# Attention and FFN kernel: another order of the last batch's residual, its row additions and the turned sums in the FFN's first stretch

## The chip, the cores and the metric

One core of one Trainium2 chip. The metric is device microseconds of one execution. The profile gives the times of single instructions in microseconds from the start of its span.

## The reference, cut

A residual cross-attention and a residual gated FFN over x of 4 batches of 512 rows and 512 columns, all in float32. The last batch's path through these lines is what the change reorders.

```python
delta = rs * (ctx @ Wo.T + bo)                               # out projection of the attention
x = x + layernorm(delta) * ln_gamma + ln_beta                # the residual: first root
h = fwht(layernorm(x) * SU_ug) / SCALE                       # second root, signs, Hadamard rotation
up, gate = h @ W_up.T * s_up, h @ W_gate.T * s_gate          # 2048 columns each
h = fwht(silu(gate) * up * SU_dp) / SCALE
x = x + h @ W_down.T * s_down                                # the rows that the FFN adds
```

## The kernel before

**Stages.** The first 927 us are attention. Batches 0 to 2 are finished there up to their rotated, normalised rows (`xs`). The last batch (`LAST`, 3) goes through its residual inside the first stretch of the FFN, from 927 to about 1048 us. Then come the remaining groups of FFN columns, up to the end.

**Units.** The first stretch computes the first 256 of the 2048 columns in eight units `u`, two for each batch. TensorE (PE) does `gate_up(u)`: 12 matmuls into the bank `up`, 12 into `gp` (each float32 product is three products of rounded parts, over four chunks). ScalarE (ACT) does the silu of `gp`. VectorE (DVE) multiplies it with `up` into `hf` (L1811, semaphore `hf_done`). ACT rounds that to the high part of `hs` (L1704), DVE subtracts for the low part (L1814). PE then does `down(u)`, 12 matmuls into four banks `yp`. Behind each second unit, DVE adds the four banks to the batch's rows, four instructions of 128x512 (`accumulate`, L1769, semaphore `y_read`). The next batch's `down` waits for these, since it writes the same banks.

**The last batch's residual** stands between the units, with two banks of its own (`up[1]`, `gp[1]`): `out_proj` (four bank fills on PE, L140); per fill one evacuation `ff_d` on DVE (L324) and its statistics (L328); the first root on ACT (L273), which needs another function table (`ACT_TABLE_LOAD`); the scaled sum into `ff_xt` (L355) and its statistics; the second root; the normalised rows `ff_xn` (L366); 16 transposes on PE (L402), four to a bank; the signs on ACT (L278, `ff_xT`); two additions of 128x1024 on DVE (L373, `butterfly`, semaphore `fly`); the rotation on PE (L424 and L425, two matmuls a bank); the high part on ACT (L292, `rotated_hi`), the low part on DVE (L384, `rotated_lo`, semaphore `xs_lo`). Units 6 and 7 take that batch as their input.

**Sums for the later groups.** From group 1 on, two batches and two chunks of columns are multiplied as a two by two block product of seven products (`products(n, w)`, six matmuls each, w = 1 gate, w = 0 up). They need sums of weight blocks (`Sums.add`, four DVE instructions of 128x256, L1470 to L1475, split by ACT L1479 and DVE L1483) and of the batches' rotated rows (`Turned.add(k)`, k = 0 to 7, DVE instructions of 128x1024, L1526, split by ACT L1530 and DVE L1534). `turned[0]` serves batches 0 and 1, `turned[1]` batches 2 and 3. The seven products are combined by three DVE additions (`ff_kept`, L1832, semaphore `summed`); product 4 of each seven waits for the first two of these, because it overwrites a bank that they read.

**What sets the order.** Each engine runs its own list, written out by hand: `unit(u)` and `beside(u)` on ACT and DVE, the calls in a row at L1980 to L2011 on PE. Semaphores alone tie the lists together. SP's queue stores and reloads the rows of the batches (L1627 to L1643).

## Time and profile before

| | us |
|---|---|
| median of the runs | 1443.54 |
| lowest run | 1441.85 |
| the profiled execution | 1444.08 |
| its span, first to last instruction | 1442.3 |
| PE busy in the span | 1414.6 (98%) |
| DVE busy | 1108.7 (77%) |
| ACT busy | 813.2 (56%) |
| mean granted TensorE clock, of full speed | 0.998 |

A timeline row is a run of like instructions: its start, its length, engine, line, what it writes and reads, the count, and in brackets how long the engine sat idle before it and which instruction ended the wait. Successive rows of PE overlap by the pipeline, so a row's length is longer than the distance to the next.

### The profile page before, as it was taken

How to read it: one execution, taken by the hardware profiler on the slowest of the kernel's cores; microseconds unless marked ns; L12 is line 12 of the kernel's file. 1: busy time of each engine (PE TensorE's matmuls, PEld its weight loads, DVE VectorE, ACT ScalarE, POOL GpSimd, SP SyncE). 2: the span in 40 equal slices, each digit the busy share in tenths (PEclk: the TensorE clock that was granted, in tenths of full speed). 3: DMA queues.
4: the chain of work that ended last, by engine and by line, in shares of the span. 5: the costliest groups of instructions: out<-in, count | busy, mean ns of one | idle time of the engine just before them, and what ended most of it. 6: DMA issues, size and time to landing. Idle time of an engine off the chain costs nothing. (4 is left out here: it accounts for less than half of the span.)

```text
span 1442.3 us, 25135 instructions
## 1 busy us (share of the span) xinstructions
PE 1414.6 (98%) x10354; PEld 956.7 (66%) x10354; DVE 1108.7 (77%) x1659; ACT 813.2 (56%) x1021; POOL 90.1 (6%) x129
## 2 busy tenths in 40 slices
PE   9999999999999999999999999998999999999999
PEld 7886333787333688333689333486788888888887
DVE  7684999885999895899885799887865566655655
ACT  4345999435999535899635799634442333323331
POOL 1010000100000100000100000110010010100100
PEclk9999999999999999999999999999999999999999
DMA  8553000636000425000424600262345454354544
GB/s 264 143 209 152 9 10 10 190 95 240 28 10 10 147 97 189 27 17 10 141 74 173 247 12 14 59 264 103 146 147 189 167 206 167 146 190 176 207 158 175
DMA packets 54994, 180.91 MB, mean 125 GB/s; under 512 B 11249, under 2 KB 25841, under 8 KB 42721
## 3 DMA queue, kind: packets, MB, share of 16 engines
q1 hardware_dynamic: 39760, 116.08, 22.3%
q0 software_dynamic: 15120, 63.23, 12.9%
q8 instruction: 82, 1.34, 0.4%
q14 instruction: 32, 0.25, 0.1%
HBM read 111.97 MB, written 67.31 MB: 124 GB/s over the span
## 5 line engine op out<-in xcount | busy, mean ns | idle before, releaser
L1007 ACT ACTIVATE cx_probs<-cx_sc,proj_mbias 128x1024 f32<-128x1024 f32 (+1 forms) x416 | 442.8, 1113 | 49.9 <-PE cx_sc L1287 28.6
L1153 DVE TENSOR_SCALAR cx_probs<-cx_probs 128x1024 f32<-128x1024 f32 (+1 forms) x416 | 269.6, 683 | 52.1 <-ACT cx_probs L1007 50.1
L1119 DVE TENSOR_TENSOR cx_padd<-cx_probs,cx_probs 128x1024 f32<-128x1024 f32 x192 | 233.6, 1217 | 0.9
L1287 PEld LDWEIGHTS cx_sc<-cx_q,cx_kt 32*128 32x128 f32 (+1 forms) x2496 | 104.4, 180 | 192.8 <-ACT cx_probs L1007 173.0
L1310 PE MATMUL cx_acc<-cx_probs,cx_vt 128*32 128x512 f32 (+1 forms) x1664 | 219.0, 598 | 3.7 <-DVE cx_probs L1153 3.7
L1287 PE MATMUL cx_sc<-cx_q,cx_kt 32*128 32x512 f32 (+1 forms) x2496 | 207.7, 426 | 10.1 <-ACT cx_probs L1007 6.9
L140 PE MATMUL ff_yp<-hand_wds,ff_held 128*128 128x512 f32 x624 | 143.7, 389 | 0.1
L140 PEld LDWEIGHTS ff_yp<-hand_wds,ff_held 128*128 128x128 f32 x624 | 117.1, 188 | 24.8 <-DVE ff_kept L1832 0.5
L1769 DVE TENSOR_TENSOR ff_x<-ff_yp,ff_x 128x512 f32<-128x512 f32 x120 | 80.4, 688 | 58.4 <-PE ff_yp L140 57.7
L1322 PE MATMUL cx_tot<-cx_padd,cx_ones 128*32 128x256 f32 x1536 | 120.8, 390 | 0.0
L951 ACT ACTIVATE cx_kt<-cx_sc,proj_bk 128x256 fp32r<-128x256 f32 (+1 forms) x96 | 44.1, 478 | 70.2 <-PE cx_sc L140 69.8
L1310 PEld LDWEIGHTS cx_acc<-cx_probs,cx_vt 128*32 128x32 f32 (+1 forms) x1664 | 51.3, 110 | 47.7 <-DVE cx_probs L1153 8.9
L1322 PEld LDWEIGHTS cx_tot<-cx_padd,cx_ones 128*32 128x32 f32 x1536 | 31.8, 108 | 71.5 <-issue 48.1
L1714 ACT ACTIVATE ff_kept<-ff_gp 128x512 f32<-128x512 f32 x42 | 25.1, 598 | 91.9 <-PE ff_gp L140 91.9
L140 PEld LDWEIGHTS cx_sc<-proj_cs_even,proj_wk 128*128 128x128 f32 x576 | 70.4, 192 | 2.3 <-issue 1.7
L140 PE MATMUL cx_sc<-proj_cs_even,proj_wk 128*128 128x256 f32 x576 | 71.7, 284 | 0.0
L979 ACT ACTIVATE cx_vt<-cx_sc 128x512 f32<-128x512 f32 (+1 forms) x52 | 30.6, 595 | 72.6 <-PE cx_sc L140 72.6
L140 PE MATMUL cx_sc<-proj_wv,proj_cs_even 128*128 128x512 f32 x288 | 68.2, 392 | 1.0 <-DVE cx_kt L1104 1.0
L140 PE MATMUL ff_gp<-ff_t_t,ff_a 128*128 128x512 f32 x252 | 63.9, 389 | 0.0
L140 PEld LDWEIGHTS cx_sc<-proj_wv,proj_cs_even 128*128 128x128 f32 x288 | 53.2, 188 | 11.9 <-DVE proj_wv L632 1.2
L1832 DVE TENSOR_TENSOR ff_kept<-ff_yp,ff_kept 128x512 f32<-128x512 f32 x28 | 19.2, 687 | 51.8 <-PE ff_yp L140 51.8
L1104 DVE SCALAR_TENSOR_TENSOR cx_kt<-cx_sc,proj_bk,cx_kt 128x256 fp32r<-128x256 f32 (+1 forms) x96 | 43.3, 483 | 14.8 <-ACT cx_kt L951 14.8
(298 smaller groups left out, 2077.0 us busy)
## 6 DMA issues: line engine op xcount, KB each, us to landing
ff_x<-scr_x SPq DMA_DIRECT2D x30, 1024.0 KB, 5.0
scr_x<-ff_x SPq DMA_DIRECT2D x28, 1024.0 KB, 4.8
proj_raw<-in_ctxT SPq DMA_DIRECT2D x20, 512.0 KB, 6.0
hand_wds<-scr_wd POOLq DMA_DIRECT2D x7, 1024.0 KB, 10.0
scr_q<-cx_q SPq DMA_DIRECT2D x3, 2048.0 KB, 6.3
cx_wo<-scr_wo POOLq DMA_DIRECT2D x3, 2048.0 KB, 13.4
scr_xs<-cx_xs POOLq DMA_DIRECT2D x3, 2048.0 KB, 7.9
cx_q<-scr_q SPq DMA_DIRECT2D x3, 1536.0 KB, 10.5
```

The source lines that it names most:

```text
L140: last = nc.tensor.matmul(out, stationary(a, c), moving(z, c), start=first and n == 0, stop=final and n == len(parts) - 1, skip_group_chec ...
L951: nc.scalar.activation(kt[:, 0, c, t0:t0 + w], kv[c][:, 0:w], ACT.Identity, bias=bk[:, c:c + 1]).then_inc(k_hi, 1)
L979: nc.scalar.activation(vt[0:n, t], kv[t - FROM[p]][0:n], ACT.Copy).then_inc(v_out, 1)
L1007: nc.scalar.activation(prob(N)[0:r], bank_of(n)[0:r], ACT.Exp, bias=mbias[0:r, b, t:t + 1], scale=SCALE).then_inc(exp_done, 1)
L1104: nc.vector.scalar_tensor_tensor(kt[:, 1, c, t0:t0 + w], kv[c][:, 0:w], bk[:, c:c + 1], kt[:, 0, c, t0:t0 + w].bitcast(F32), ALU.add, ALU. ...
L1119: nc.vector.tensor_tensor(padd[z][(g * QP + j) % 2][:], prob(2 * i + z)[:], prob(2 * i + 2 + z)[:], ALU.add).then_inc(added[z], 1)
L1153: nc.vector.tensor_scalar(prob(N)[0:r], prob(N)[0:r], LOW, HIGH, ALU.max, ALU.min).then_inc(clip_done, 1)
L1287: last = nc.tensor.matmul(bank_of(2 * i + h // 2)[0:r, h % 2], kt[own, z, c, t * P:t * P + r], q[own, y, c], start=n == 0, stop=n == 2)
L1310: last = nc.tensor.matmul(acc[h * HD:(h + 1) * HD], vt[0:r, t, (4 * c + h) * HD:(4 * c + h + 1) * HD], prob(N + h // 2)[0:r, h % 2], start ...
L1322: last = nc.tensor.matmul(tot[h * HD:(h + 1) * HD, cols], ones[:], padd[h // 2][(g * QP + j) % 2][:, h % 2, cols], start=j == 0 and half = ...
L1714: nc.scalar.activation(kept[k][:], part_banks[w][Sums.BANK[product]][:], ACT.Copy).then_inc(copied, 1)
L1769: nc.vector.tensor_tensor(rows_tile(s)[:, j], bank[:], rows_tile(s)[:, j], ALU.add).then_inc(y_read, 1)
```

## The change

On PE the transposes of the first two banks move into the middle of `gate_up(5)`, between its `up` and its `gp`; those of the other two go between the halves of `gp`. The rotation moves ahead of `down(5)`. Two of PE's waits on `y_read` ask for fewer rows. On ACT the second root moves from behind unit 3 to between the silu and the rounding of unit 4; the signs go ahead of the silu of unit 5; the splits are dealt out anew. On DVE the additions of batch 0's rows go one by one between the evacuations of the out projection; the additions of batch 1's rows stand behind the rounding of unit 4; those of batch 2 stand in unit 5; the last batch's four are taken in the order 2, 3, 0, 1; `Turned.add(6)` and `(7)` move from unit 3 to units 5 and 6. No instruction's work is changed. The diff, cut:

```diff
-    def first_moments(self, nc, dve, r, b, rows=False):
+    def first_moments(self, nc, dve, r, b, rows=None):
         for j in range(ST):
             if rows:
                 self.add_beta(nc, dve, r, b, j)
             self.delta(nc, dve, r, b, j)
+            if rows:
+                rows(j)
...
             @block.scalar
                     elif u == 2:
                         chain.root(nc, act, LAST, 0)
-                    elif u == 3:
-                        chain.root(nc, act, LAST, 1)
                     elif u == 5:
-                        chain.signs(nc, act, room, LAST)
+                        chain.rotated_hi(nc, act, room, LAST, range(2))
                         sums.split_hi(nc, act, 1, 1)
-                        chain.rotated_hi(nc, act, room, LAST)
+                        chain.rotated_hi(nc, act, room, LAST, range(2, HC))
                         act.wait_ge(last_out, 16)
                         act.wait_ge(chain.xn_done, B * ST)
-                        for n in Turned.SPLIT[1:]:
+                        for n in Turned.SPLIT[1:-1]:
                             turned[0].split_hi(nc, act, n)
+                    elif u == 6:
+                        turned[0].split_hi(nc, act, Turned.SPLIT[-1])
                         sums.split_hi(nc, act, 1, 0)
                 def unit(u):
+                    if u == 5:
+                        chain.signs(nc, act, room, LAST)
...
+                    if u == 4:
+                        chain.root(nc, act, LAST, 1)
...
             @block.vector
-                    for j in range(ST):
+                    for j in tiles or ((2, 3, 0, 1) if s == LAST else range(ST)):
...
                     elif u == 2:
-                        chain.first_moments(nc, dve, room, LAST, rows=True)
+                        chain.first_moments(nc, dve, room, LAST, rows=lambda j: accumulate(0, (j,)))
                         chain.scaled(nc, dve, room, LAST)
                     elif u == 3:
                         chain.residual_sum(nc, dve, room, LAST)
                         chain.residual_moments(nc, dve, room, LAST)
-                        dve.wait_ge(gate_done, 2 * GC)
-                        for k in range(6, 8):
-                            turned[0].add(nc, dve, k)
...
                     elif u == 5:
                         sums.add(nc, dve, 1, 1)
-                        chain.butterfly(nc, dve, room, LAST)
+                        chain.rotated_lo(nc, dve, room, LAST, range(2))
                         turned[0].split_lo(nc, dve, 1)
+                        chain.rotated_lo(nc, dve, room, LAST, range(2, HC))
                         sums.add(nc, dve, 1, 0)
-                        chain.rotated_lo(nc, dve, room, LAST)
                         sums.split_lo(nc, dve, 1, 1)
-                        for n in Turned.SPLIT[1:]:
-                            turned[0].split_lo(nc, dve, n)
+                        accumulate(2)
+                        dve.wait_ge(gate_done, 2 * GC)
+                        turned[0].add(nc, dve, 6)
                 def unit(u):
+                    if u == 5:
+                        chain.butterfly(nc, dve, room, LAST)
...
+                    if u == 4:
+                        beside(u)
                     dve.wait_ge(h_hi, u + 1)
...
                     if u == 4:
-                        beside(u)
-                    if u % GC == 0 and u:
-                        accumulate(u // GC - 1)
-                    if u and u != 4:
+                        accumulate(1)
+                    if u in (1, 2, 3, 5):
                         beside(u)
                     if u == 6:
+                        turned[0].add(nc, dve, 7)
+                        for n in Turned.SPLIT[1:]:
+                            turned[0].split_lo(nc, dve, n)
+                    if u == 7:
                         sums.split_lo(nc, dve, 1, 0)
...
             @block.tensor
+                    split_product(nc, up[buffer(u)][:], lambda t, c: ugs[:, 0, t, c, own], lambda t, c: xs[b][:, t, c])
+                    if u == 5:
+                        chain.transposes(nc, pe, room, LAST, range(2))
+                    split_product(nc, gp[buffer(u)][:], lambda t, c: ugs[:, 1, t, c, own], lambda t, c: xs[b][:, t, c],
+                                  chunks=2)
+                    if u == 5:
+                        chain.transposes(nc, pe, room, LAST, range(2, HC))
+                    split_product(nc, gp[buffer(u)][:], lambda t, c: ugs[:, 1, t, c + 2, own], lambda t, c: xs[b][:, t, c + 2],
+                                  chunks=2, first=False, resumed=True).then_inc(gate_done, 1)
...
-                            pe.wait_ge(y_read, rows(n - 1, 6 if n else 7) if n < SU - 1 else rows(n - 2, 6))
+                            pe.wait_ge(y_read, rows(n - 1, 6 if n else 5) if n < SU - 1 else rows(n - 2, 6))
                         if product == 2 and w == 0 and n == 0:
-                            pe.wait_ge(y_read, B * ST)
+                            pe.wait_ge(y_read, B * ST - 2)
...
                 gate_up(5)
-                chain.transposes(nc, pe, room, LAST, range(2))
                 down(4)
-                chain.transposes(nc, pe, room, LAST, range(2, HC))
+                chain.rotation(nc, pe, room, LAST)
                 down(5)
-                chain.rotation(nc, pe, room, LAST)
                 gate_up(6)
```

DVE around unit 4, before: the end of the second statistics (L97), the two last turned sums (L1526 into `ff_t_over`), unit 4's product `ff_hf` and the low part of `ff_hs`, the steps behind the second root (L104 to L112), the normalised rows `ff_xn`.

```order
L97 TENSOR_TENSOR all_parts<-all_parts 128x4
L1526 TENSOR_TENSOR ff_t_over<-hand_xs_55,ff_t_whole_12906 128x1024
L1526 TENSOR_TENSOR ff_t_over<-ff_t_over,hand_xs_55 128x1024
L1811 SCALAR_TENSOR_TENSOR ff_hf_12871<-ff_up,hand_scale,ff_silu_12869 128x512
L1814 TENSOR_TENSOR ff_hs_12873<-ff_hf_12871,ff_hs_12873 128x512
L104 RECIPROCAL all_parts<-all_parts 128x4
L106 TENSOR_TENSOR all_parts<-all_parts 128x4
L108 TENSOR_TENSOR all_parts<-all_parts 128x4
L110 TENSOR_SCALAR all_parts<-all_parts 128x4
L112 TENSOR_TENSOR all_parts<-all_parts 128x4
L366 TENSOR_SCALAR ff_xn<-ff_xt,all_parts 128x512 x4
L1526 TENSOR_TENSOR ff_t_whole_12910<-ff_xs 128x1024
```

The same place in the changed kernel:

```order
L97 TENSOR_TENSOR all_parts<-all_parts 128x4
L1817 SCALAR_TENSOR_TENSOR ff_hf_12871<-ff_up,hand_scale,ff_silu_12869 128x512
L104 RECIPROCAL all_parts<-all_parts 128x4
L106 TENSOR_TENSOR all_parts<-all_parts 128x4
L108 TENSOR_TENSOR all_parts<-all_parts 128x4
L110 TENSOR_SCALAR all_parts<-all_parts 128x4
L112 TENSOR_TENSOR all_parts<-all_parts 128x4
L368 TENSOR_SCALAR ff_xn<-ff_xt,all_parts 128x512 x4
L1528 TENSOR_TENSOR ff_t_whole_12910<-ff_xs 128x1024
L1822 TENSOR_TENSOR ff_hs_12873<-ff_hf_12871,ff_hs_12873 128x512
L1775 TENSOR_TENSOR ff_x_1<-ff_yp,ff_x_1 128x512 x4
L375 TENSOR_TENSOR ff_xR<-ff_xT 128x1024 x2
```

Unit 4's product now follows the statistics at once, the root's steps and the normalised rows follow it, and the low part of `ff_hs`, batch 1's rows (`ff_x_1`) and the two additions of the rotation (`ff_xR`) come behind them.

ACT around the second root, before: the table load and the root (L273), the load and the silus of units 4 and 5 with their roundings, the signs `ff_xT`.

```order
L273 ACT_TABLE_LOAD
L273 ACTIVATE all_parts<-all_parts 128x4
L1701 ACT_TABLE_LOAD
L1701 ACTIVATE ff_silu_12869<-ff_gp,hand_scale 128x512
L1704 ACTIVATE ff_hs_12873<-ff_hf_12871 128x512
L1701 ACTIVATE ff_silu_12870<-ff_gp,hand_scale 128x512
L1704 ACTIVATE ff_hs_12874<-ff_hf_12872 128x512
L278 ACTIVATE ff_xT<-ff_up,all_su 128x512
L278 ACTIVATE ff_xT<-ff_gp,all_su 128x512
L278 ACTIVATE ff_xT<-ff_up,all_su 128x512
L278 ACTIVATE ff_xT<-ff_gp,all_su 128x512
```

The same place in the changed kernel:

```order
L1705 ACTIVATE ff_silu_12869<-ff_gp,hand_scale 128x512
L273 ACT_TABLE_LOAD
L273 ACTIVATE all_parts<-all_parts 128x4
L1710 ACTIVATE ff_hs_12873<-ff_hf_12871 128x512
L278 ACTIVATE ff_xT<-ff_up,all_su 128x512
L278 ACTIVATE ff_xT<-ff_gp,all_su 128x512
L278 ACTIVATE ff_xT<-ff_up,all_su 128x512
L278 ACTIVATE ff_xT<-ff_gp,all_su 128x512
L1705 ACT_TABLE_LOAD
L1705 ACTIVATE ff_silu_12870<-ff_gp,hand_scale 128x512
L1710 ACTIVATE ff_hs_12874<-ff_hf_12872 128x512
```

The silu of unit 4 now stands ahead of the load for the root, and the four signs stand ahead of the load and the silu of unit 5.

DVE in units 6 and 7, before: the products, batch 2's rows (`ff_x_0`), the split of the second weight sums (`ff_a`), the turned sums of batches 2 and 3 (`ff_t_whole_12911`), the first two additions `ff_kept`.

```order
L1811 SCALAR_TENSOR_TENSOR ff_hf_12871<-ff_up,hand_scale,ff_silu_12869 128x512
L1814 TENSOR_TENSOR ff_hs_12873<-ff_hf_12871,ff_hs_12873 128x512
L1769 TENSOR_TENSOR ff_x_0<-ff_yp,ff_x_0 128x512 x4
L1483 TENSOR_TENSOR ff_a<-ff_a_whole,ff_a 128x1792
L1811 SCALAR_TENSOR_TENSOR ff_hf_12872<-ff_up,hand_scale,ff_silu_12870 128x512
L1814 TENSOR_TENSOR ff_hs_12874<-ff_hf_12872,ff_hs_12874 128x512
L1526 TENSOR_TENSOR ff_t_whole_12911<-ff_xs 128x1024 x2
L1526 TENSOR_TENSOR ff_t_whole_12911<-ff_t_whole_12911,ff_t_whole_12910 128x1024
L1526 TENSOR_TENSOR ff_t_whole_12911<-ff_t_whole_12911 128x1024
L1832 TENSOR_TENSOR ff_kept_12895<-ff_up,ff_kept_12895 128x512
L1832 TENSOR_TENSOR ff_kept_12896<-ff_up,ff_kept_12896 128x512
```

The same place in the changed kernel, from the last turned sum of batches 0 and 1 on:

```order
L1528 TENSOR_TENSOR ff_t_over<-ff_t_over,hand_xs_55 128x1024
L1536 TENSOR_TENSOR ff_t_t_12904<-ff_t_whole_12906,ff_t_t_12903 128x1024 x2
L1536 TENSOR_TENSOR hand_xs_56<-ff_t_over,hand_xs_56 128x1024
L1817 SCALAR_TENSOR_TENSOR ff_hf_12872<-ff_up,hand_scale,ff_silu_12870 128x512
L1822 TENSOR_TENSOR ff_hs_12874<-ff_hf_12872,ff_hs_12874 128x512
L1485 TENSOR_TENSOR ff_a<-ff_a_whole,ff_a 128x1792
L1528 TENSOR_TENSOR ff_t_whole_12911<-ff_xs 128x1024 x2
L1528 TENSOR_TENSOR ff_t_whole_12911<-ff_t_whole_12911,ff_t_whole_12910 128x1024
L1528 TENSOR_TENSOR ff_t_whole_12911<-ff_t_whole_12911 128x1024
L1842 TENSOR_TENSOR ff_kept_12895<-ff_up,ff_kept_12895 128x512
L1842 TENSOR_TENSOR ff_kept_12896<-ff_up,ff_kept_12896 128x512
```

Batch 2's rows have gone from here to unit 5; a turned sum and three splits of 128x1024 have come in ahead of unit 7's product, and the split of `ff_a` has moved behind it.

## Rows read from the trace of the kernel before

**Rows 1.** Windows: length, then busy us (count) of PE, PEld, DVE, ACT, POOL.

```profile
973.80:1048.20 74.40, 69.17 (x292) 52.60 (x291) 60.37 (x88) 33.62 (x47) 0.55 (x1) 1.00 0.32 119
1048.20:1404.00 355.80, 355.80 (x1571) 294.74 (x1570) 217.78 (x322) 122.54 (x178) 37.06 (x54) 1.00 0.49 178
```

**Rows 2.** Timeline of PE, the first stretch of the FFN: start, length, idle before.

```profile
973.85 2.88 PE L140 MATMUL ff_yp<-hand_wds,ff_hs 128*128 128x512 f32 x12
978.04 3.06 PE L140 MATMUL ff_up<-ff_xs,hand_ugs 128*128 128x512 f32 x12 [1.30 <-DVE ff_hf L1811]
980.93 2.89 PE L140 MATMUL ff_gp<-ff_xs,hand_ugs 128*128 128x512 f32 x12
983.66 0.60 PE L402 MATMUL ff_up<-all_ident,ff_xn 128*128 128x128 f32 x4
984.09 0.60 PE L402 MATMUL ff_gp<-all_ident,ff_xn 128*128 128x128 f32 x4
985.79 3.04 PE L140 MATMUL ff_yp<-hand_wds,ff_hs 128*128 128x512 f32 x12 [1.10 <-DVE ff_x L1769]
...
993.02 1.12 PE L424 MATMUL ff_up<-ff_xR,all_had 128*128 128x512 f32 x2 [0.58 <-DVE ff_xR L373]
...
999.13 1.02 PE L425 MATMUL ff_gp<-ff_xR,all_had 128*128 128x512 f32 x2
1001.57 3.01 PE L140 MATMUL ff_up<-ff_xs,hand_ugs 128*128 128x512 f32 x12 [1.41 <-DVE ff_xs L384]
...
1012.65 3.06 PE L140 MATMUL ff_yp<-hand_wds,ff_hs 128*128 128x512 f32 x12
...
1029.92 1.66 PE L140 MATMUL ff_yp<-ff_t_t,ff_a 128*128 128x512 f32 x6 [0.62 <-DVE ff_x L1769]
```

**Rows 3.** Timeline of ACT, the second root and the signs.

```profile
974.96 0.21 ACT L273 ACTIVATE all_parts<-all_parts 128x4 f32<-128x4 f32 x1 [5.38 <-DVE all_parts L97]
975.18 1.28 ACT L1701 ACT_TABLE_LOAD   x1
976.47 0.69 ACT L1701 ACTIVATE ff_silu<-ff_gp,hand_scale 128x512 f32<-128x512 f32 x1
...
989.30 0.69 ACT L278 ACTIVATE ff_xT<-ff_up,all_su 128x512 f32<-128x512 f32 x1 [1.09 <-PE ff_up L402]
```

**Rows 4.** Timeline of DVE, the last batch's residual, then the turned sums.

```profile
960.45 0.75 DVE L324 SCALAR_TENSOR_TENSOR ff_d<-ff_gp,all_rs,all_bo 128x512 f32<-128x512 f32 x1 [0.78 <-PE ff_gp L140]
...
966.86 0.75 DVE L1811 SCALAR_TENSOR_TENSOR ff_hf<-ff_up,hand_scale,ff_silu 128x512 f32<-128x512 f32 x1
...
974.84 1.22 DVE L1526 TENSOR_TENSOR ff_t_over<-hand_xs,ff_t_whole 128x1024 f32<-128x1024 f32 x1
...
977.24 0.74 DVE L1811 SCALAR_TENSOR_TENSOR ff_hf<-ff_up,hand_scale,ff_silu 128x512 f32<-128x512 f32 x1
978.68 0.69 DVE L1814 TENSOR_TENSOR ff_hs<-ff_hf,ff_hs 128x512 fp32r<-128x512 f32 x1 [0.70 <-ACT ff_hs L1704]
979.29 0.17 DVE L104 RECIPROCAL all_parts<-all_parts 128x4 f32<-128x4 f32 x1
...
980.29 1.91 DVE L366 TENSOR_SCALAR ff_xn<-ff_xt,all_parts 128x512 f32<-128x512 f32 x4
...
983.26 2.47 DVE L1769 TENSOR_TENSOR ff_x<-ff_yp,ff_x 128x512 f32<-128x512 f32 x4
...
990.61 2.36 DVE L373 TENSOR_TENSOR ff_xR<-ff_xT 128x1024 f32<-128x1024 f32 x2 [1.23 <-ACT ff_xT L278]
...
994.02 0.42 DVE L1470 TENSOR_TENSOR ff_a_whole<-ff_a_whole 128x256 f32<-128x256 f32 x1
...
1001.43 2.01 DVE L1483 TENSOR_TENSOR ff_a<-ff_a_whole,ff_a 128x1792 fp32r<-128x1792 f32 x1
...
1022.54 0.69 DVE L1832 TENSOR_TENSOR ff_kept<-ff_up,ff_kept 128x512 f32<-128x512 f32 x1 [0.67 <-PE ff_up L140]
```

**Rows 5.** Timeline of SP's queue: the load of batch 2's rows.

```profile
975.46 0.32 SPq L1627 DMA_DIRECT2D ff_x<-scr_x  x1
```

More of the change, by code:

```diff
@@ L285, in butterfly_hi, with rotated_hi @@
             nc.scalar.activation(r.fs[:, 0, c], r.xR[:, c], ACT.Copy).then_inc(self.fly_hi, 1)
-    def rotated_hi(self, nc, act, r, b):
-        for c in range(HC):
+    def rotated_hi(self, nc, act, r, b, chunks=range(HC)):
+        for c in chunks:
             act.wait_ge(self.rot_done, b * HC + c + 1)
@@ L379, in butterfly_lo, with rotated_lo @@
             nc.vector.tensor_tensor(r.fs[:, 1, c], r.xR[:, c], r.fs[:, 0, c].bitcast(F32), ALU.subtract).then_inc(self.fly_lo, 1)
-    def rotated_lo(self, nc, dve, r, b):
-        for c in range(HC):
+    def rotated_lo(self, nc, dve, r, b, chunks=range(HC)):
+        for c in chunks:
             dve.wait_ge(self.xs_hi, b * HC + c + 1)
@@ L1754, in _, with accumulate @@
             def _(dve):
-                def accumulate(s):
+                def accumulate(s, tiles=None):
                     b = BATCHES[s]
@@ L1920, in gate_up @@
                     at_least(pe, hf_done, u if 2 < u < UN - 1 else u - 1)
-                    for w, acc in ((0, up), (1, gp)):
-                        last = split_product(nc, acc[buffer(u)][:], lambda t, c: ugs[:, w, t, c, i * P:(i + 1) * P],
-                                             lambda t, c: xs[b][:, t, c])
-                    last.then_inc(gate_done, 1)
+                    own = slice(i * P, (i + 1) * P)
+                    split_product(nc, up[buffer(u)][:], lambda t, c: ugs[:, 0, t, c, own], lambda t, c: xs[b][:, t, c])
[7 more added lines that the diff above has]
+                                  chunks=2, first=False, resumed=True).then_inc(gate_done, 1)
                 def down(u):
```

## Prediction

> **What bounds the kernel now.** I read the clock and the windows first, then PE's timeline of the first stretch, then DVE and ACT at the places where PE waits. The reader is to see three things. First, PE sets the end: between 1048.2 and 1404 us it is busy for 355.80 of 355.80 us, so whatever ends earlier before 1048.2 ends earlier at the end, and nothing else does. Second, what can be won is small: between 973.8 and 1048.2 PE is busy 69.17 of 74.40 us, so 5.23 us idle [rows 1]. Third, five waits make nearly all of it: 1.30 for unit 4's product on DVE, 1.10 for the row additions of batch 1, 0.58 for the rotation's additions, 1.41 for the last low part of the rotated rows, 0.62 for the last batch's row additions [rows 2]. Together 5.01.
>
> A wait costs more than its printed idle. A fill of 12 matmuls at full pace moves PE on by 2.73 (980.93 to 983.66) though its row is 2.88 long, so about 0.15 of each row's end overlaps the next; and a fill after a wait moves PE on by 2.89 (978.04 to 980.93), 0.16 more [rows 2]. With some 0.3 for each, the five are 5.01 + 5 x 0.3 = 6.5 us. The fill at 1012.65 is 3.06 long instead of 2.88 and shows no printed wait [rows 2]: another 0.2, for the row additions of batch 2. In all 6.7 us.
>
> **The change part by part**, in the trace's clock; a date with no row is worked out from the dates in front of it. Instructions of 128x512 on DVE follow each other at 0.60 (four in 2.47, one is 0.69), those of 128x1024 at 1.14 (two in 2.36, one is 1.22) [rows 4].
>
> *Row additions between the bank fills.* Batch 0's four additions go behind the four evacuations. The first three lie in gaps where DVE waits for PE (0.78 ahead of the evacuation at 960.45); the fourth lies behind that evacuation, where no gap is, so all that follows is 0.60 later. Unit 3's product moves from 966.86 to 967.46 and ends at 968.21 [rows 4]. PE wants it when `down(2)` ends; `down(3)` starts at 973.85, and `gate_up(4)` in front of it has two fills of 2.72, so 968.41. Cover 0.2 us; if it is gone, each 0.1 costs 0.1. SP stores batch 0's rows later, but its next step waits for the last batch's sum anyway, which comes behind unit 3's product; batch 2's rows are loaded from 976 instead of 975.46 [rows 5] and wanted at 998.7, so nothing waits.
>
> *Second root.* The statistics ended at 974.92 (the root at 974.96 waits for them) [rows 3]; now 975.52. The two turned sums ahead of unit 4's product, 974.84 to 977.24 [rows 4], are gone from here, so the product runs from 975.44 to 976.19. PE wants it at 973.85 + 2.72 = 976.57. The silu for it starts when PE has ended the gate fill, 974.1, because no table load stands before it (before: 975.18 to 976.46, [rows 3]); it ends at 974.8. The wait of 1.30 goes. The load for the root runs 974.8 to 976.1, the root to 976.3, the steps behind it take 1.00 (979.29 to 980.29) and the four normalised rows 1.91 [rows 4]: 979.24. The transposes, now behind the `up` fill of `gate_up(5)`, are wanted at 976.57 + 2.72 = 979.29. Cover 0.05: the tightest of all. If it is late by x, the price is x plus up to 0.16 for the restart.
>
> *Transposes, signs, rotation's additions.* PE: two banks at 0.43 each (983.66 to 984.09) [rows 2], half a gate fill, two banks, half a fill: `down(4)` is wanted at 979.29 + 4 x 0.43 + 2.72 = 983.73. ACT does the first two signs by 981.2 at 0.69 [rows 3], before PE wants those banks again at 981.51; the last two by 983.5. DVE between: one turned sum to 980.3, the low part to 980.9, batch 1's additions to 983.37. So the wait of 1.10 goes, with 0.36 to spare. The two additions of the rotation run 983.5 to 985.86 [rows 4]; the rotation is wanted at 983.73 + 2.72 = 986.45: the 0.58 goes. The load for unit 5's silu, 1.28, lies beside them (983.5 to 984.8, silu to 985.5); DVE is free for its product at 985.8.
>
> *Rotation before `down(5)`.* Eight row pairs take 993.02 to 999.13 plus one, 0.87 each [rows 2], 1.73 for a bank. The third bank, wanted at 989.9, needs the low part of the first. On DVE unit 5's product starts at 985.8, its low part 1.44 later (977.24 to 978.68), then four weight sums of 0.42 with small gaps, 1.67 [rows 4]: 989.5, and the low part ends at 990.1. A new wait of 0.2, with restart 0.4. The last low part ends at 995.3; `gate_up(6)` now follows `down(5)` at 993.7 + 2.72 = 996.4: the 1.41 goes.
>
> *Units 6 and 7 and the products.* PE runs `gate_up(6)`, `gate_up(7)` and `down(6)` without a wait: products(0, 1) start at 996.4 + 5 x 2.72 = 1010.0, where before they started at 1012.65 + 2.89 = 1015.54 [rows 2]. DVE's list cannot follow as fast. Unit 6's product is tied to the silu of PE's fill, 1002.9; its low part is done at 1004.9; then one turned sum and three splits of 1.14 (1009.4), unit 7's product and low part (1.44 + 0.60, 1011.5), the split of the weight sums of 2.01 at 1001.43 [rows 4] (1013.4), four turned sums at 1.14 and a small gap (1018.1), and the two additions that product 4 waits for, done at 1018.1 + 0.60 + 0.69 = 1019.4. Product 4 is the seventh: wanted at 1010.0 + 6 x 1.36 = 1018.2 (six matmuls are half a fill). Before, the second addition ended at 1022.54 + 0.69 = 1023.23 [rows 4], ahead of its product. So a new wait of 1.2 us, with restart 1.35. This is the one large term that goes against the change; queued behind the late additions are only the third addition and ACT's silus, which nobody wants so early.
>
> *Order 2, 3, 0, 1.* Product 5 of the next seven writes bank 2. DVE reads it first now, 0.8 us after `down(7)`, while product 1 takes 1.36: the 0.62 goes. Behind it I put 0.3 for two small waits (products 4 and 7 later on), as DVE comes 1 us later against PE than before.
>
> *The sum.* 6.7 - 0.4 - 1.35 - 0.3 = 4.65 us saved. On the profiled execution 1444.08 - 4.65 = 1439.4; on the median of the runs, 0.54 lower, 1438.9. I take 1439.1.
>
> **One rule against the trace.** After the second load the silu starts at 976.47, where the load that began at 975.18 has ended after 1.28 [rows 3]: a load costs its own length and no more. The Trainium skill, page "ScalarE: Activation LUTs", section "What ACT_TABLE_LOAD costs", states some 1.38 us of draining behind each load, 2.66 us in all. By that rule the normalised rows would come 1.38 later and the sum would be near that of rival (a) below; the trace does not agree, and the sum keeps 1.28.
>
> **The rivals.** (a) *A table load holds ACT for about twice its row, 2 x 1.28, where it now stands between two dependent steps.* Then the normalised rows come 1.28 later and PE waits 1.28 - 0.05 + 0.16 = 1.4 ahead of the transposes; unit 5's silu comes another 1.28 late, of which 0.3 is covered, and the rotation's third bank waits 1.0 more: 4.65 - 2.4 = 2.25 saved, 1441.8. For: the cover of the transposes is only 0.05. Against: the silu at 976.47, right behind its load [rows 3]. The Trainium skill's rule above speaks for this rival. (b) *DVE is late all along*: the 0.05 and the 0.2 do not hold, and product 4 waits 2 us instead of 1.2, as it would if DVE's 16.5 us from 1002.9 to 1019.4 took 5% more. It takes back 1.5 to 3 us: about 1441.6. For: on my dates DVE idles less than 3 us between 995 and 1019. Against: all its durations come from rows of the same instructions. (c) *No wait at product 4*, because PE comes later or DVE's splits overlap more: 4.65 + 1.35 = 6.0 saved, 1438.0 or a little less. (d) *The change does not do what it says*: the waits only change their names, and `products` start at 1015.5 as before: 1443.5. Against: each removed wait has its own cover above. (e) *Slower*: one queue, DVE between unit 6's product and the second `ff_kept` addition, becomes the bound of the stretch. From 1002.9 its work would have to run 1.2 + 4.65 = 5.9 us later than I worked out, 22.4 us instead of 16.5, before the gain is gone; at 24 us the time is 1445.5. It would take instructions a third longer than their rows; nothing in the trace shows such.
>
> **How the numbers follow.** Forecast 0.66 with its own range 1437.8 to 1440.8 (covers and small waits by 0.8 us, and runs that differ by a us); (a) 0.05, (b) 0.13, (c) 0.10, (d) 0.03, (e) 0.03. From 1435.8 to 1443.2 lie the forecast, (a), (b) and (c); the upper end takes in that the runs of before lie between 1441.85 and 1444.08, the lower end the whole 6.7 won on the lowest run, 1435.2, nearly. 2%, about what a measurement of this kernel can tell from no change, is 29 us: no case comes near it. Faster 0.01, same 0.98, slower 0.01.
>
> **What would show it.** In the changed profile: PE's windows from the start of the FFN's first stretch to its row tiles shorter by 4 to 5 us, with the part behind as long as before; no wait for `ff_hf`, for `ff_x` or for the last `ff_xs`; a wait of about 1 us before the last `up` fill of the first seven products, released by `ff_kept`; the signs on ACT between the root and a load. Wrong would be: a wait of PE ahead of the transposes above 0.5 us (a), one at `gate_up(4)` (b), none at product 4 (c), or products(0, 1) that start later than 1012.

## The result and the profile after

| | before | changed |
|---|---|---|
| median of the runs, us | 1445.71 (7 runs; 1443.54 of the first three) | 1438.61 (7 runs, 1437.80 to 1440.04) |
| profiled execution, us | 1444.08 | 1438.35 |
| its span, us | 1442.3 | 1436.4 |
| first FFN matmul to first `ff_held` matmul, us | 120.74 | 116.19 |

The ratio of the runs is 0.9956, with a 95% interval of 0.9945 to 0.9967: the same by the bound of 2%, and faster by an amount whose interval does not reach zero. One run of before, 1997.49 us, is among the seven but not in the ratio; the median of the other six is 1444.67. The forecast was 1439.1 us, 4.65 us saved. Median against median the runs are thus some 6 us apart, and the profiled executions 5.7.

First the page of the changed kernel: the span, and busy time with its share and count for each engine.

```profile
span 1436.4 us, 25138 instructions
...
PE 1411.4 (98%) x10354; PEld 956.8 (67%) x10354; DVE 1108.1 (77%) x1659; ACT 813.2 (57%) x1021; POOL 90.1 (6%) x129
```

The counts are those of before's work: nothing was removed. PE is busy 1411.4 us where it was 1414.6, so not only idle time went; the windows put 0.91 of the 3.2 into the stretch that the change reorders and the rest ahead of it. Next the windows of both kernels, before first, from the first FFN matmul to the first one that reads `ff_held` (where [rows 1] end their first window), and from there to the end of the span. Columns as in [rows 1]; the last three figures of a row are the mean granted clock of TensorE as a share of full speed, the busy share of the DMA engines, and the GB/s that they moved.

```profile
927.46:1048.20 120.74, 115.51 (x495) 90.94 (x495) 100.31 (x153) 47.55 (x66) 10.20 (x15) 1.00 0.46 170
1048.20:1442.30 394.10, 390.81 (x1723) 323.04 (x1721) 237.30 (x351) 129.64 (x189) 37.06 (x54) 1.00 0.48 176
```

```profile
926.14:1042.33 116.19, 114.60 (x494) 91.08 (x495) 100.10 (x154) 47.52 (x66) 10.19 (x15) 1.00 0.49 177
1042.33:1436.40 394.07, 390.78 (x1723) 323.12 (x1721) 237.42 (x351) 129.65 (x189) 37.05 (x54) 1.00 0.49 176
```

Two things are to be seen. Behind the stretch the two kernels take 394.10 and 394.07: what is won ahead of it stays won, nothing is given back. And the stretch is 4.55 shorter, of which 3.64 is idle time (120.74 - 115.51 = 5.23 before, 116.19 - 114.60 = 1.59 after) and 0.91 is busy time. That 0.91 is the longer fills behind a wait, which the prediction had counted as restart and overlap. The remaining 1.3 us of the spans lies ahead of 927 us, in code that the change leaves alone; a section below takes it up.

PE's timeline of the changed kernel, the rows that answer to [rows 2]:

```profile
972.53 2.88 PE L140 MATMUL ff_yp<-hand_wds,ff_hs 128*128 128x512 f32 x12
975.25 2.88 PE L140 MATMUL ff_up<-ff_xs,hand_ugs 128*128 128x512 f32 x12
977.97 0.64 PE L404 MATMUL ff_up<-all_ident,ff_xn 128*128 128x128 f32 x4
...
982.52 2.89 PE L140 MATMUL ff_yp<-hand_wds,ff_hs 128*128 128x512 f32 x12
985.25 1.02 PE L426 MATMUL ff_up<-ff_xR,all_had 128*128 128x512 f32 x2
...
988.87 1.13 PE L426 MATMUL ff_up<-ff_xR,all_had 128*128 128x512 f32 x2
...
995.14 2.88 PE L140 MATMUL ff_up<-ff_xs,hand_ugs 128*128 128x512 f32 x12
...
1008.74 1.52 PE L140 MATMUL ff_up<-hand_xs,ff_a 128*128 128x512 f32 x6
...
1015.54 1.52 PE L140 MATMUL ff_gp<-hand_xs,ff_a 128*128 128x512 f32 x6
1018.19 1.61 PE L140 MATMUL ff_up<-hand_xs,ff_a 128*128 128x512 f32 x6 [1.13 <-DVE ff_kept L1842]
1019.64 2.88 PE L140 MATMUL ff_yp<-hand_wds,ff_hs 128*128 128x512 f32 x12
...
1030.61 1.65 PE L140 MATMUL ff_gp<-hand_xs,ff_a 128*128 128x512 f32 x6
...
1038.17 1.61 PE L140 MATMUL ff_up<-ff_t_t,ff_a 128*128 128x512 f32 x6 [0.44 <-ACT ff_kept L1720]
...
1042.33 7.87 PE L140 MATMUL ff_yp<-hand_wds,ff_held 128*128 128x512 f32 x34
```

The FFN begins 1.32 us earlier here, so a date of before stands 1.32 lower. Of the five waits of [rows 2] none is left: `gate_up(5)` starts at 975.25 straight behind `down(3)`, `down(4)` at 982.52 straight behind the last half of `gp`, and so on to products(0, 1) at 1008.74. Three new ones stand there: the third rotation bank at 988.87 (0.18 behind its pace, no idle time printed), product 4 at 1018.19 with 1.13, and product 7 of products(1, 1), the fifth in order, at 1038.17 with 0.44 (0.21 before). The row at 1030.61, product 4 of the second seven, starts 0.09 late without a printed wait. ACT, as [rows 3]:

```profile
972.73 0.69 ACT L1705 ACTIVATE ff_silu<-ff_gp,hand_scale 128x512 f32<-128x512 f32 x1 [5.22 <-PE ff_gp L140]
973.44 1.28 ACT L273 ACT_TABLE_LOAD   x1
974.73 0.20 ACT L273 ACTIVATE all_parts<-all_parts 128x4 f32<-128x4 f32 x1
...
981.49 0.69 ACT L278 ACTIVATE ff_xT<-ff_gp,all_su 128x512 f32<-128x512 f32 x1
982.20 1.28 ACT L1705 ACT_TABLE_LOAD   x1
983.49 0.69 ACT L1705 ACTIVATE ff_silu<-ff_gp,hand_scale 128x512 f32<-128x512 f32 x1
```

The silu of unit 4 runs ahead of the load, and both loads cost their row: the root starts 0.01 behind the first, the silu of unit 5 0.01 behind the second. DVE, as [rows 4]:

```profile
974.08 0.75 DVE L1817 SCALAR_TENSOR_TENSOR ff_hf<-ff_up,hand_scale,ff_silu 128x512 f32<-128x512 f32 x1
...
975.98 1.92 DVE L368 TENSOR_SCALAR ff_xn<-ff_xt,all_parts 128x512 f32<-128x512 f32 x4
...
979.55 2.48 DVE L1775 TENSOR_TENSOR ff_x<-ff_yp,ff_x 128x512 f32<-128x512 f32 x4
982.21 2.36 DVE L375 TENSOR_TENSOR ff_xR<-ff_xT 128x1024 f32<-128x1024 f32 x2 [0.18 <-ACT ff_xT L278]
...
1001.51 0.75 DVE L1817 SCALAR_TENSOR_TENSOR ff_hf<-ff_up,hand_scale,ff_silu 128x512 f32<-128x512 f32 x1 [0.53 <-ACT ff_silu L1705]
...
1009.55 0.69 DVE L1822 TENSOR_TENSOR ff_hs<-ff_hf,ff_hs 128x512 fp32r<-128x512 f32 x1 [0.70 <-ACT ff_hs L1710]
1010.16 2.02 DVE L1485 TENSOR_TENSOR ff_a<-ff_a_whole,ff_a 128x1792 fp32r<-128x1792 f32 x1
1012.10 2.35 DVE L1528 TENSOR_TENSOR ff_t_whole<-ff_xs 128x1024 f32<-128x1024 f32 x2
...
1016.76 1.28 DVE L1842 TENSOR_TENSOR ff_kept<-ff_up,ff_kept 128x512 f32<-128x512 f32 x2
```

Unit 4's product runs at 974.08 and not behind two turned sums. Batch 1's additions end at 982.03, 0.49 ahead of `down(4)`, and those of the rotation at 984.57, 0.68 ahead of the rotation, so the waits of 1.10 and 0.58 have no cause left. The second half of the list is the price of that: from unit 6's product at 1001.51 on, DVE idles only ahead of the two low parts, 0.70 each, and its `ff_kept` additions end at 1016.76 + 1.28 = 1018.04, when product 4 had been due at 1016.90.

### The profile page after: what moved, and what is told of

It is laid out like the page before. It is cut to its first block and busy times, and to the rows that moved or that the text cites. A ratio compares the mean times of both kernels' runs of the same rounds, so it can differ in the third digit from the quotient of the medians.

```text
span 1436.4 us, 25138 instructions
## 1 busy us (share of the span) xinstructions
PE 1411.4 (98%) x10354; PEld 956.8 (67%) x10354; DVE 1108.1 (77%) x1659; ACT 813.2 (57%) x1021; POOL 90.1 (6%) x129
## 3 DMA queue, kind: packets, MB, share of 16 engines
q1 hardware_dynamic: 39760, 116.08, 22.4%
```

## Experiments

Each kernel is the changed one with one edit, unless it says otherwise. "Stretch" is from the first FFN matmul to the first that reads `ff_held`, on PE's timeline; a forecast of it needs no knowledge of what the attention does. Each variant has one profile, unless it says otherwise; two profiles of one kernel differ by up to 0.12 us in the stretch, so smaller differences are not read. No run undoes alone the edits against the waits of 1.10 and 0.58; for those the DVE dates above are the evidence.

**The two kernels again.** The kernel before was profiled twice more, on two chips, and the changed one once more, with five timed runs.

> The kernel before once more, for the 1.3 us that the profile after gained ahead of the FFN (its first FFN matmul started at 926.14, before at 927.46). The stretch means: from the first FFN matmul to the first matmul of the row tiles, 120.74 us before and 116.19 after. Theory: the 1.3 us is scatter of the attention stage, which the change doesn't touch; this run then starts its FFN anywhere from 925 to 929, more than 0.3 away from 927.46 more likely than not, and its stretch is 120.7 within 0.1 with the same five waits. Rival: the changed program has a lastingly shorter attention stage (other places of its code): this run starts the FFN at 927.5 within 0.3.

> The kernel before a third time, for the attention stage. Theory (scatter): the FFN's first matmul starts somewhere from 925 to 929 us, and over all runs of this study before and after overlap; the stretch is 120.7 within 0.1. Rival (lasting difference): it starts at 927.5 within 0.3 and all runs of changed kernels at 926.1 within 0.3.

> The changed kernel, timed beside the kernel before on one chip. Two readings of the 5.9 us between the two profiled spans. (1) The stretch gives 4.55 us and the rest is the number of places ahead of the FFN where TensorE's granted clock was at half for some 3.4 us (two in the profiled run of before, one in that of the changed kernel, 3.4 x 0.5 = 1.7 us each, as an estimate from those rows). Then the stretch is 116.2 +- 0.2 us again, and runs of the two kernels that show the same mean granted clock differ by 4.5 +- 0.6 us in span. (2) The change itself shortens the attention by about 1.3 us. Then runs of the same mean clock differ by 5.9 us.

Measured: stretches of 120.69 and 120.81 for the kernel before, 116.23 for the changed one. So the 4.55 stands: three profiles of the one and two of the other are each within 0.12 us. The start of the FFN does not stand: 927.47 and 925.26 in the same kernel. The first of these alone came out as its rival had it, within 0.3 of 927.46; the second decided against the rival. Timed on one chip, the changed kernel has a median of 1438.48 us against 1444.67 (ratio 0.9961, interval 0.9948 to 0.9973).

**Second weight split later.** It tests the largest adverse term: on DVE the split of 2.02 us moves from behind unit 7's low part to behind the three additions of the first seven products.

```diff
-                    if u == 7:
-                        sums.split_lo(nc, dve, 1, 0)
...
+                sums.split_lo(nc, dve, 1, 0)
```

> The changed kernel, with the low split of the second weight sums (2.01 us on DVE) moved from behind unit 7's low part to behind the three additions of the first seven products. Theory: product 4 waits because of what DVE has queued ahead of the second addition; 1.94 us less of it takes away the whole wait of 1.13, with its restart 1.3: stretch 114.9 within 0.2, the third bank's wait and the later ones unchanged. Rival: the wait is for the products' own chain (PE, ACT's copy, addition): then it stays at 1.1 and the stretch is 116.2.

Measured 114.87: 1.32 less. The row of product 4 in this run, with the product ahead of it:

```profile
1015.78 1.52 PE L140 MATMUL ff_gp<-hand_xs,ff_a 128*128 128x512 f32 x6
1017.14 1.52 PE L140 MATMUL ff_up<-hand_xs,ff_a 128*128 128x512 f32 x6
```

It follows the sixth product at the pace of 1.36, without a wait. So product 4 waited for DVE's queue and for nothing else, and a split that nobody wants so early (it is read from `products(0, 0)` on, 1022.36 in the changed kernel) had been put ahead of additions that PE wants.

**Turned sums back.** `Turned.add(6)` and `(7)` stand in unit 3 again, ahead of unit 4's product.

```diff
                     elif u == 3:
...
+                        dve.wait_ge(gate_done, 2 * GC)
+                        for k in range(6, 8):
+                            turned[0].add(nc, dve, k)
...
-                        turned[0].add(nc, dve, 6)
...
-                        turned[0].add(nc, dve, 7)
```

> The changed kernel with Turned.add(6) and (7) back in unit 3, ahead of unit 4's product. Theory: unit 4's product comes 2.4 us later against a cover of 0.4, so PE waits some 2.0 at the up fill of gate_up(5); but DVE then has 2.3 us less in units 5 and 6 and the wait at product 4 goes. Net 2.2 - 1.3 = 0.9 to 1.1 more than the changed kernel: stretch 117.2 within 0.3. Rival: the two sums cost their full place, 2.2 us and nothing comes back at product 4: stretch 118.4.

Measured 117.31. The first wait of [rows 2] is back, and product 4 has no printed wait any more:

```profile
976.75 3.02 PE L140 MATMUL ff_up<-ff_xs,hand_ugs 128*128 128x512 f32 x12 [1.87 <-DVE ff_hf L1818]
979.61 0.63 PE L404 MATMUL ff_up<-all_ident,ff_xn 128*128 128x128 f32 x4
...
1017.20 1.52 PE L140 MATMUL ff_gp<-hand_xs,ff_a 128*128 128x512 f32 x6
1018.71 1.63 PE L140 MATMUL ff_up<-hand_xs,ff_a 128*128 128x512 f32 x6
```

The wait is 0.57 longer than before's 1.30: with batch 0's rows between the evacuations, DVE reaches unit 4's product 0.59 later against PE (47.94 us behind the first FFN matmul in the changed kernel, 47.35 in the run below with those rows in one piece), which the changed kernel hides under its cover. Product 4 still comes 0.15 behind its pace, where it was 1.29 behind. So the sums are a load that must stand somewhere on DVE: where they were they cost a wait of 1.87, where they are they cost the 1.13 at product 4. Moving them is worth 1.1 us, not the wait that it removes.

**Second root back** behind unit 3's rounding on ACT, so that the table load comes ahead of unit 4's silu again.

```diff
+                    elif u == 3:
+                        chain.root(nc, act, LAST, 1)
...
-                    if u == 4:
-                        chain.root(nc, act, LAST, 1)
```

> The changed kernel with the second root back behind unit 3's rounding, ahead of unit 4's silu. Theory: the silu of unit 4 then starts behind the statistics, the root and a load of 1.28, and unit 4's product is 2.4 us later against a cover of 0.4: PE waits 2.0 at gate_up(5), and nothing of it comes back, as DVE idles meanwhile: stretch 116.2 + 2.1 = 118.3 within 0.3. Rival: the silu's place costs nothing because the product was tied to DVE's list alone: stretch 116.2.

Measured 119.89, a miss by 1.6. PE's rows and the windows around them:

```profile
978.29 4.61 PE L140 MATMUL ff_up<-ff_xs,hand_ugs 128*128 128x512 f32 x12 [1.81 <-DVE ff_hf L1817]
982.74 0.60 PE L404 MATMUL ff_up<-all_ident,ff_xn 128*128 128x128 f32 x4
```

```profile
976.00:978.00 2.00, 0.48 (x3) 0.06 (x1) 0.52 (x1) 1.44 (x2) 0.00 (x0) 1.00 0.64 156
...
979.00:982.50 3.50, 3.50 (x10) 2.72 (x9) 3.46 (x7) 0.00 (x0) 0.00 (x0) 0.51 0.23 94
```

The wait itself is there, 1.81. But the fill of 12 matmuls behind it moves PE on by 4.45 us (978.29 to 982.74), where the same fill behind the wait of 1.87 in the run before this one takes 2.86 (976.75 to 979.61): 1.59 more, and the granted clock says why. It is 0.51 from 979.0 to 982.5, the lower of the two levels, 1.2 GHz. In the run with the turned sums back it is 1.00 there:

```profile
979.00:982.50 3.50, 3.50 (x24) 2.90 (x23) 3.50 (x7) 1.27 (x2) 0.00 (x0) 1.00 0.00 0
```

Without the 1.59 the stretch would be 118.30, what was expected. To see whether it was chance, the kernel ran again:

> The second root alone back behind unit 3's rounding, a second time. Its first run had a stretch of 119.89 us with the granted clock at 0.51 from 979.0 to 982.5 us, behind a wait of 1.81 us. If the placement costs only the wait, this run has either the full clock there and a stretch of 118.2 +- 0.2 us, or the half clock again and 119.9. If the placement itself costs the 3.7 us (something besides wait and clock), a run with the full clock shows 119.9 all the same.

Measured 119.92, with the same fill at 4.37 and the clock low again:

```profile
978.40:981.80 3.40, 3.40 (x11) 2.66 (x10) 3.36 (x7) 0.00 (x0) 0.00 (x0) 0.56 0.26 108
```

So the clock fell at this place in both profiles; what the stretch is at full clock with this placement was not seen in a profile. The ten timed runs have a median of 1443.06 us, 4.6 above the changed kernel's; the one run of them with a mean clock of 0.999 has a span of 1438.8, 2.7 above the 1436.1 of the changed kernel's profile at that clock. Putting the load in front of the silu thus costs its wait and, in both profiles, the clock behind it.

**Last batch's rows in the old order**, 0 to 3, with the two old numbers in PE's waits.

```diff
-                    for j in tiles or ((2, 3, 0, 1) if s == LAST else range(ST)):
+                    for j in tiles or range(ST):
...
-                            pe.wait_ge(y_read, rows(n - 1, 6 if n else 5) if n < SU - 1 else rows(n - 2, 6))
+                            pe.wait_ge(y_read, rows(n - 1, 6 if n else 7) if n < SU - 1 else rows(n - 2, 6))
...
-                            pe.wait_ge(y_read, B * ST - 2)
+                            pe.wait_ge(y_read, B * ST)
```

> The changed kernel with the last batch's rows added in the order 0, 1, 2, 3 and PE's two waits asking for all of them, as before. Theory: product 5 of the second seven waits again, 0.62 printed, 0.9 with overlap and restart; some 0.4 of it comes back in the two small waits behind it: stretch 116.7 within 0.3. Rival: DVE reaches these additions in time anyway and nothing changes: 116.2.

Measured 116.74, and the wait is the fifth of [rows 2] to the hundredth:

```profile
1023.52 1.65 PE L140 MATMUL ff_yp<-ff_t_t,ff_a 128*128 128x512 f32 x6 [0.62 <-DVE ff_x L1775]
...
1037.62 1.63 PE L140 MATMUL ff_up<-ff_t_t,ff_a 128*128 128x512 f32 x6 [0.21 <-ACT ff_kept L1720]
```

The edit is worth 0.55, less than the wait of 0.62: the small waits that come after it (0.44 at 1038.17 in the changed kernel, 0.21 here) grow when it goes.

**Rotation back behind `down(5)`.**

```diff
                 down(4)
-                chain.rotation(nc, pe, room, LAST)
                 down(5)
+                chain.rotation(nc, pe, room, LAST)
                 gate_up(6)
```

> The changed kernel with the rotation behind down(5) again. Theory: down(5) then waits for unit 5's low part, which DVE makes behind the rotation's additions (1.2 to 1.5 us), and gate_up(6) waits again for the last low part of the rotated rows (1.4 printed): stretch 116.2 + 3.3 = 119.5 within 0.4; the place of the rotation is the largest single part of the gain. Rival: only the wait of 1.4 returns, 1.7 in all: 117.9.

Measured 119.63, as expected from the sum of two waits:

```profile
986.66 3.02 PE L140 MATMUL ff_yp<-hand_wds,ff_hs 128*128 128x512 f32 x12 [1.25 <-DVE ff_hs L1822]
...
997.96 3.03 PE L140 MATMUL ff_up<-ff_xs,hand_ugs 128*128 128x512 f32 x12 [1.41 <-DVE ff_xs L386]
...
1021.55 1.61 PE L140 MATMUL ff_up<-hand_xs,ff_a 128*128 128x512 f32 x6 [1.52 <-DVE ff_kept L1842]
```

The 1.41 for the last low part is that of [rows 2]. Ahead of it `down(5)` now waits 1.25 for its own low part, which comes early enough only if the rotation's eight pairs of matmuls stand in front. And DVE, later by that, makes product 4 wait 1.52 instead of 1.13. This one line of PE's list is worth 3.4 of the 4.55 us, given the rest.

**Batch 0's rows in one piece**, ahead of the four evacuations, as before the change.

```diff
-                        chain.first_moments(nc, dve, room, LAST, rows=lambda j: accumulate(0, (j,)))
+                        accumulate(0)
+                        chain.first_moments(nc, dve, room, LAST, rows=lambda j: None)
```

> The changed kernel with batch 0's four row additions ahead of the evacuations of the out projection in one piece, as before. Theory: they lay on cover on either side; nothing waits for them: stretch 116.2 within 0.1, and unit 3's product 0.6 earlier against PE or the like. Rival: the one-by-one places are part of the gain: stretch longer by 0.5 or more.

Measured 116.19: this part of the change neither gains nor costs anything here.

**Split later, low parts first.** The later split of above, and the first weight sums behind the first two rotated low parts, with ACT's split of them behind all four high parts.

```diff
-                        chain.rotated_hi(nc, act, room, LAST, range(2))
+                        chain.rotated_hi(nc, act, room, LAST)
                         sums.split_hi(nc, act, 1, 1)
-                        chain.rotated_hi(nc, act, room, LAST, range(2, HC))
...
-                        sums.add(nc, dve, 1, 1)
                         chain.rotated_lo(nc, dve, room, LAST, range(2))
-                        turned[0].split_lo(nc, dve, 1)
+                        sums.add(nc, dve, 1, 1)
                         chain.rotated_lo(nc, dve, room, LAST, range(2, HC))
+                        turned[0].split_lo(nc, dve, 1)
```

> The split of the second weight sums goes behind unit 7's loop as in the run with that split alone, and the first weight sums go behind the first two rotated low parts, with ScalarE's split of them behind all four rotated high parts. By my reading of the changed kernel the third rotation bank waits for a low part that stands behind four sums of 0.42 us; with the sums behind it that wait of about 0.2 us goes and the last low part comes about as much earlier: stretch 114.5 +- 0.2 us, against 114.87 with the later split alone. If the rotation's chain is set by ScalarE's high parts instead, the stretch stays at 114.9; if the first weight sums become late for the first product, it is over 115.2.

Measured 114.67. The third bank, last row here, keeps the pace of 0.86:

```profile
988.05 1.02 PE L426 MATMUL ff_gp<-ff_xR,all_had 128*128 128x512 f32 x2
988.91 1.02 PE L427 MATMUL ff_gp<-ff_xR,all_had 128*128 128x512 f32 x2
989.77 1.02 PE L426 MATMUL ff_up<-ff_xR,all_had 128*128 128x512 f32 x2
```

So the wait of the third bank went with DVE's four sums out of its way. The edit moves ACT's split as well, and no run parts the two. It is worth 0.20 against the run with the later split alone, one profile each and not far above the 0.12 by which profiles of one kernel differ. Timed beside the changed kernel: 1437.18 us against 1438.48 and 1444.67 (ratio to the kernel before 0.9954, interval 0.9940 to 0.9967). The intervals of the two kernels overlap, so the runs do not part them; the stretch does, 114.67 against 116.23.

## What the attention does to the spans

All the profiles in one table: where the FFN starts, near which dates ahead of it the granted clock was at half, the stretch, and what follows it.

| profile | FFN from, us | clock at half near | stretch, us | behind, us |
|---|---|---|---|---|
| before | 927.46 | 362, 802 | 120.74 | 394.10 |
| before, second | 927.47 | 362, 802 | 120.69 | 394.04 |
| before, third | 925.26 | 362 | 120.81 | 394.03 |
| changed | 926.14 | 582 | 116.19 | 394.07 |
| changed, second | 925.80 | 582 | 116.23 | 394.07 |
| split later | 926.37 | 582 | 114.87 | 394.06 |
| low parts first | 927.18 | 139, 582 | 114.67 | 394.05 |
| turned sums back | 925.59 | 362 | 117.31 | 394.00 |
| root back | 927.20 | 139, 582 | 119.89 | 394.01 |
| root back, second | 926.57 | 139, 582 | 119.92 | 394.01 |
| last rows back | 925.08 | 582 | 116.74 | 394.08 |
| rotation back | 926.11 | 362 | 119.63 | 394.06 |
| first rows back | 926.39 | 139, 802 | 116.19 | 394.02 |

The windows show what such a place is, first of the profile of before, then of the changed kernel:

```profile
359.00:362.00 3.00, 1.07 (x14) 0.50 (x12) 1.39 (x2) 2.94 (x5) 0.00 (x0) 1.00 1.00 404
362.00:366.00 4.00, 3.93 (x28) 1.49 (x32) 3.35 (x5) 3.14 (x4) 0.00 (x0) 0.57 0.12 42
```

```profile
359.00:362.00 3.00, 1.09 (x14) 0.50 (x12) 1.39 (x2) 2.94 (x5) 0.00 (x0) 1.00 0.98 395
362.00:366.00 4.00, 3.72 (x40) 1.31 (x40) 3.62 (x5) 3.91 (x5) 0.00 (x0) 1.00 0.11 36
```

At 359 to 362 PE is busy 1.07 of 3 us in the one and 1.09 in the other; then the clock is 0.57 over the next 4 us in the one, with 28 matmuls done, and 1.00 in the other, with 40 done. The same thin place comes near 139, 362, 582 and 802 us of the attention, and in each profile the clock fell behind one or two of the four. The seven profiles with one such place start the FFN at 925.76 us on the mean, the six with two at 927.05: 1.3 us apart, with a scatter of up to 0.7 either way; the estimate put on record was 1.7 for a place. Before's first profile has two and the changed kernel's has one, which goes with the 1.32 us that the spans differ by besides the stretch.

The rival reading, that the change itself shortens the attention, finds no support: the three starts of before (925.26 to 927.47) and the ten of the changed kernel and its variants (925.08 to 927.20) overlap.

The first reading was put on record as number (1) for the second profile of the changed kernel, and the runs bear out part of it. Among runs with a mean clock of 0.999, seven of before on that chip have spans of 1440.6 to 1441.7 (median 1440.7); the changed kernel's profiled run there has 1436.1: 4.6 apart, the stretch's gain. But at 0.998 five of before have 1442.7 to 1443.5 and two of the changed kernel 1436.4 and 1436.7, 6 to 7 apart, and at 0.997 the one of before has 1446.5 and the two of the changed kernel 1437.2 and 1437.5, some 9 apart: outside the 4.5 +- 0.6 that was expected. Three digits of a mean clock do not say where it fell, and why the median of before's runs lies 6.2 above and not 4.6 stays open. Whether before's own waits let the clock fall inside its stretch in some of those runs, as the root's old place did, no profile here shows.

## Why the prediction was right

**The sum.** Forecast 4.65 saved in the stretch, measured 4.55. From the first FFN matmul to `down(3)` both kernels take 46.39 us; all that differs comes behind it, and the prediction's dates less 1.32 are the trace's to about 0.1: transposes forecast 977.97, seen 977.97; rotation 985.13, seen 985.25; `gate_up(6)` 995.08, seen 995.14; products(0, 1) 1008.68, seen 1008.74; end of the second `ff_kept` addition 1018.08, seen 1018.04.

**Term by term.** Saved, 6.7 forecast: 4.55 plus the losses below (0.28 + 1.38 + 0.47, and 0.11 at the transposes, under the covers) is 6.79. So on the average the five waits cost their printed idle time and some 0.3 more, as the prediction had it. The third rotation bank, 0.4 forecast: 0.28 (0.18 late, and 0.96 instead of 0.86 to the next row). Product 4, 1.35 forecast: PE goes from the sixth product to `down(7)` in 1019.64 - 1015.54 = 4.10 instead of 2 x 1.36, 1.38; the run that took its cause away won 1.32. Small waits, 0.3 forecast: 0.24 around 1030.61, and 0.69 around product 7 of products(1, 1) (1036.20 to 1040.97 for three products of 1.36) where before lost 0.46, so 0.47 more in all: the one term that was clearly too small. The prediction placed it at products 4 and 7 without working out a date.

**The covers.** That of the normalised rows, 0.05: they were done at 975.98 + 1.92 = 977.90 for transposes due at 977.97; the four banks and the two half fills between them still took 4.55 (977.97 to 982.52) where 4 x 0.43 + 2.72 = 4.44 had been counted. That of unit 3's product, 0.2: `gate_up(4)` takes 2.77 to its second fill and not 2.72, which cost nothing, since the run with the old order ended its stretch at the same date.

**The rivals.** (a) is refuted: root and silu start 0.01 us behind their loads, each load 1.28. The Trainium skill's page "ScalarE: Activation LUTs", section "What ACT_TABLE_LOAD costs", states some 1.28 us for the load and some 1.38 us for a drain, 2.66 us for a switch. ACT's rows agree with the 1.28 and show no drain on either side: the load at 973.44 starts 0.02 us behind the silu's end, and the root 0.01 behind the load's. (b), DVE late all along, did not come: its date for `ff_kept` was met to 0.04. (c) failed at product 4, which waits. (d) failed: products start 6.8 us earlier in the trace, 5.5 in the stretch. (e) did not come: DVE's queue took the 16.5 us that was worked out (1001.51 to 1018.04). Its threshold of 22.4 us was wrong, though. The 1.2 us of the wait at product 4 had been taken off in the 4.65 already and were added to them once more; 16.5 + 4.65 = 21.2 us would have eaten the gain, and 24 us would have meant 1446.6 and not 1445.5.

**The time itself.** The forecast, 1439.1 against 1438.61, is nearer than its working allows, and that is luck. The median of before that it started from was that of three runs, 1443.54; all its runs but the long one have 1444.67, and from there 4.65 saved would have been 1440.0. The runs differ by 6 us and the stretch by 4.55, and the rest was in no term of the sum. The stretch is the part that the working can claim. Nor is 2% what a measurement of this kernel can tell from no change, as the prediction had it: the interval of the ratio is 0.0022 wide and leaves 1 well outside.

## What to carry to other kernels

When work is moved out of a wait on the engine that ends last, follow the queue of the helping engine to its next date: here two turned sums and their splits moved from one wait of PE to the next, and the gain was the difference. Order a helper's queue by when its results are wanted; a split of 2 us that nobody wanted yet cost 1.3 us only by standing ahead of two additions. And compare stretches from a start to an end in the trace, not spans, when a change is worth a few us: the spans of one and the same kernel differed here by 2.2 us, ahead of the code that the change touches.

## What was not expected of the hardware

The granted clock fell to its lower level for a few us behind short thin places of TensorE, in every profile once or twice in the attention, and the same thin place had it in one run and not in another (1.07 and 1.09 us busy of 3). In the stretch a single wait of 1.81 us was followed by it in two profiles of two, at a cost of 1.5 to 1.6 us; a wait of 1.87 at the same instruction, with the turned sums back, was not. What tells the two apart is not settled here. The wait of 1.81 thus cost about twice what its row prints: from `down(3)` to the transposes PE took 9.14 us (973.60 to 982.74) where the changed kernel takes 5.44.
